# A DLRM cross tower on one core: another order of the first two tiles, and two more pairs split in the last five steps

## Chip, cores and metric

The kernel runs on one core of a Trainium2 chip, in one launch. The metric is the device time of an execution in microseconds (us). The kernel before took 889.71 us in the median of 3 runs (886.52 to 889.82). Its inputs are dense features (512 x 16), ids (512 x 48), 48 embedding tables of 32 columns, and the weights of two cross layers and a small top network, all in fp32.

## The reference

What is computed, cut to what matters (B is 512 samples, F 48 features, K 32 embedding columns, C 128 outputs of a cross layer):

```python
e = stack([tbl_f[ids[:, f]] for f in range(48)], axis=1)   # (B, F, K)
x0 = transpose(e, (0, 2, 1))                               # (B, K, F)
xk = x0
for i, (W, b) in enumerate(((W0, b0), (W1, b1))):
    cross = einsum('bkf,bkg->bkfg', x0, xk).reshape(B, K, F * xk.shape[2])
    z = relu(cross @ W + b)                                # (B, K, 128)
    if i != 1:
        xk, direct = split(z, 2, axis=2)                   # 64 feed layer 1, 64 go out
    else:
        direct = z
    results.append(direct)
h = concatenate([concatenate(results, axis=2).sum(axis=1), dense_ctx], axis=1)   # (B, 208)
y = relu(relu(h @ W_top1 + b_top1) @ W_top2 + b_top2) @ W_top3
```

## The kernel before, in words

**Tiles.** The 512 x 32 pairs (sample, embedding column) are columns; a tile is 512 of them (16 samples by 32 columns), so there are 32 tiles. For a tile, GpSimd gathers the embedding rows (six indirect DMAs, `gather`, L418), TensorE transposes them (`transpose`, L461), ScalarE copies the result to SBUF (`take_x`, L673), and one DMA writes it to DRAM (`save_x`, L264). From there DMAs read it back several times over: `put_left` (L273) makes the left factors with 8 features repeated 16 times, `put_right_x` (L285) the right factors with 16 features repeated 8 times, and `double_x`, `put_left_mix` and `put_right_mix` the one mixed block. `take_right` (L695) copies a right factor from SBUF to one of four PSUM banks. Layer 1 takes its right factors in the same way from y, the first half of layer 0's output: `save_y` (L296), `put_right_y` (L300), `take_right`.

**Pairs.** The cross products of a tile are 17 pairs of chunks (128 products by 512 columns each): pairs 0 to 4 belong to layer 0 and pairs 5 to 16 to layer 1. VectorE multiplies a pair (L643 into a ring of eight slots `prod`, L634 into PSUM `pprod`), and TensorE multiplies it with the weights, adding up in `acc0` or `acc1`. A pair is of a kind, by `KIND`: **N** is multiplied in fp32 (L485, two matmuls); **P** and **D** are split: ScalarE rounds the product to fp32r (`high`, L704), GpSimd (P, L426) or VectorE (D, L648) subtracts that from the product (`low`), and TensorE makes six fp32r matmuls, four of the high half (L499, L500) and two of the low half (L510). **H** splits one chunk of the pair alone (L495 for the other). The halves lie in a ring of seven slots (`SPLIT_RING`).

**Steps.** Step s takes the five layer-0 pairs of tile s and the twelve layer-1 pairs of tile s - 1, in the order 0 to 16 on every engine; TensorE takes the low half of a pair two pairs after its high half (`LOW_LAG`). Each engine walks this order by itself and waits on semaphores, so what stands early in an engine's order holds up all that comes later on it. At fixed places in the order ScalarE has `relu1` of tile s - 2 (after pair 3, waits for TensorE's last low half of step s - 1), `relu0` (after pair 9), `take_x` (after pair 15) and the copies of the right factors (`ACT_RIGHT`, and `START_RIGHT` for tile 1). TensorE transposes tile s + 2 ahead of pair 13 of step s (`PE_ROWS`), and waits for all six gathers of that tile there. Pair 16 is an H up to step 27 and a P from step 28 (`RELIEF_UNTIL`).

**GpSimd's order** is written by `gathers_of_step`: the gathers that are due in a step are spread over its low halves.

```python
todo = [(n, j) for n in range(GATHERED_FIRST, TILES) for j in range(GATHERS)]
done = [min(len(todo), 2 * x if x < 2 else 6 * x + 2) for x in (s, s + 1)]
...
for n, j in enumerate(lows):
    for part, number in todo[len(todo) * n // len(lows):len(todo) * (n + 1) // len(lows)]:
```

**The start.** In step 0 pairs 1 and 4 are N and the other three are split. The right factors of tile 0 come by DMA and ScalarE like all others, and those of y for tile 0 go through DRAM. Sixteen matmuls without use, and four more ahead of each of pairs 1 to 4 (`WARM`, `WARM_MORE`), fill TensorE's waits.

Of the kernel before, what the change touches and what calls it, by code (L numbers as in the profile page):

```python
# [14 lines left out]
HID = C // 2  # L15
# [34 lines left out]
HURRY = NP0 - 1  # L50
assert KIND[RELIEF] == KIND[HURRY] == "P"
# [8 lines left out]
SPLIT = [j for j in range(NP) if KIND[j] != "N"]  # L60
NATIVE = [j for j in range(NP) if KIND[j] == "N" or j in (RELIEF, HURRY)]
PLAIN_FIRST = NATIVE + SPLIT
RING = 8
SPLIT_RING = 7
# [11 lines left out]
GATHER_BUFS = 6  # L76
GATHERED_FIRST = 4
# [12 lines left out]
START_RIGHT = {0: (0, 5), 1: (0, 6), 2: (1, 3), 3: (1, 2), 4: (1, 4), 5: (1, 4), 6: (1, 8), 7: (1, 8)}  # L90
START_ROWS_2 = (1, 5)
START_X_2 = (1, 6)
START_RELU0 = (1, 0)
WARM, WARM_MORE = 16, 4

def right_place(t, g):

    at, ahead = ACT_RIGHT[g]
    return START_RIGHT[g] if t == 1 else (t - ahead, at)  # L100

# [9 lines left out]
def relu0_place(t):  # L111
    return START_RELU0 if t == 0 else (t, ACT_RELU0)
# [13 lines left out]
ORDER = [(s, j) for s in range(TILES + 1) for j in range(NP) if present(s, j)]  # L126
# [15 lines left out]
def contraction_counts():  # L142

    counts = {}
    for n in range((TILES + 1) * NP + LOW_LAG):
        s, j = divmod(n, NP)
        if present(s, j) and kind(s, j) == "N":
            counts[s, j] = len(counts) + 1
        s, j = divmod(n - LOW_LAG, NP)
# [8 lines left out]
def build(nc, ids, bases, dense, table, w0_plain, w0_split, w1_plain, w1_split, b0, b1, wt1, bt1, wt2, bt2, wt3,  # L158
          out):
    with ExitStack() as ctx:  # L160
# [9 lines left out]
        N0N, N0S = (2 * sum(1 for j in kinds if j < NP0) for kinds in (NATIVE, SPLIT))  # L170
        N1N, N1S = (2 * sum(1 for j in kinds if j >= NP0) for kinds in (NATIVE, SPLIT))
# [13 lines left out]
        w_full = sb("w_full", [P, N0N + N1N, C], F32)  # L185
# [38 lines left out]
        x_doubled = sem("x_doubled")  # L224
        landed = [sem(f"landed{g}") for g in range(NG)]
# [79 lines left out]
        def _(sp):  # L305
# [35 lines left out]
            sp.wait_ge(right_in[1], 1)  # L341
# [5 lines left out]
            sp.wait_ge(right_in[3], 1)  # L347
            put_right_x(sp, 1, 3)
            sp.wait_ge(x_doubled, 16 * 2)
            sp.wait_ge(right_in[2], 1)  # L350
            for b in range(NBX):
                put_right_mix(sp, 1, b)
            for t in (0, 1):
                put_left(sp, t, NA - 1)

            for s in range(TILES):
                if s:
                    sp.wait_ge(y_ready, s + 1)
                    if s >= 2:
                        for g in range(NGX, NG):  # L360
                            sp.wait_ge(landed[g], 16 * (s - 1))
                    save_y(sp, s)
                sp.wait_ge(y_saved, 16 * (s + 1))
                for g in range(NGX, NG):
                    if s:
                        sp.wait_ge(right_in[g], s)
                    put_right_y(sp, s, g)
# [34 lines left out]
                sp.wait_ge(x_doubled, 16 * (t + 1))  # L402
# [10 lines left out]
        def _(pool):  # L413
# [38 lines left out]
        def _(pe):  # L452
            def transpose(t):
                pe.wait_ge(gathered[t], 16 * GATHERS)
                if t >= 2:
                    pe.wait_ge(multiplied, MULT[t - 2, LAST[6]] + 1 if t > 2 else MULT[1, LAST[2]] + 1)
# [22 lines left out]
            def contract_plain(s, j):  # L479
# [379 lines left out]
```

## Time and profile before

| | |
|---|---|
| median of 3 runs | 889.71 us |
| the profiled execution's own time | 888.48 us |
| its span, first to last instruction | 886.7 us |
| TensorE matmul busy | 855.8 us (97%) |
| VectorE busy | 816.5 us (92%) |
| GpSimd busy | 764.3 us (86%) |
| ScalarE busy | 614.2 us (69%) |
| share of TensorE in the chain that ended last | 90% |
| mean granted TensorE clock | 0.994 |

All times inside the profile are counted from the span's start. A row of the timeline gives an instruction's start, its length, its engine and line, what it writes and reads, how many like it were merged, and in brackets how long its engine had been idle before it and what ended that.
### The profile page before, as it was taken

Reading aid. Unit: us, or ns where it says so; the run is one execution under the profiler, and the core shown is the slowest. Engines: PE = TensorE matmul, PEld = TensorE weight load, DVE = VectorE, ACT = ScalarE, POOL = GpSimd, SP = SyncE. Lnnn points to the kernel's source line nnn. Section 1 sums busy time; section 2 is a strip of 40 time slices with the busy share of each in tenths; the row PEclk is TensorE's granted clock in tenths of the full one; section 3 lists DMA queues with packets and bytes.
Section 4 is the critical chain, followed back from the end, with each engine's and each line's share of the span. In section 5 each row is a group of like instructions: output and inputs, shape, how many; then the busy total and the mean of one; then the engine's idle time right before and its main releaser. Section 6 shows DMA issues by size and latency. Waiting matters only on the chain.

```text
span 886.7 us, 10230 instructions
## 1 busy us (share of the span) xinstructions
PE 855.8 (97%) x3051; PEld 570.9 (64%) x3051; DVE 816.5 (92%) x714; ACT 614.2 (69%) x777; POOL 764.3 (86%) x453
## 2 busy tenths in 40 slices
PE   3689999999999999999999999999999999999999
PEld 2456666666666666666666666666666666666664
DVE  3668999999999999999999999999999999999990
ACT  2366767777676877767677777767777777787752
POOL 6888999999999999999999999999999987777751
PEclk9899999999999999999999999999999999999999
DMA  6846768665765656566555666655565676556200
GB/s 209 229 130 184 193 183 213 194 186 155 190 170 150 163 165 191 160 178 184 150 158 157 191 164 178 181 167 149 150 186 166 178 186 163 154 148 169 54 1 0
DMA packets 105770, 143.58 MB, mean 162 GB/s; under 512 B 38369, under 2 KB 41697, under 8 KB 105266
## 3 DMA queue, kind: packets, MB, share of 16 engines
q1 hardware_dynamic: 98274, 138.75, 56.1%
q0 software_dynamic: 6144, 3.16, 2.3%
q10 hardware_dynamic: 1296, 1.02, 0.5%
q8 instruction: 24, 0.39, 0.2%
q14 instruction: 32, 0.26, 0.1%
HBM read 135.53 MB, written 10.49 MB: 165 GB/s over the span
## 4 chain that ended last, share of the span: by engine, by line
PE 90%; POOL 4%; DVE 2%; issue 2%; ACT 1%; DMA 0%; SPq 0%; ACTq 0%; DVEq 0%
PE acc L485 30%; PE acc L499 19%; PE acc L510 19%; PE acc L500 18%; POOL rows L418 3%; PE acc L495 3%; DVE prod L643 1%; POOL prod_lo L426 1%; PE right L557 1%; PE right L461 1%; DVE prod_lo L648 1%; DVE pprod L634 0%; PE acc L565 0%; PE pprod L565 0%; ACT prod_hi L704 0%
## 5 line engine op out<-in xcount | busy, mean ns | idle before, releaser
L426 POOL TENSOR_TENSOR prod_lo<-prod,prod_hi 128x1024 fp32r<-128x1024 f32 x255 | 579.0, 2284 | 65.6 <-ACT prod_hi L704 63.4
L643 DVE TENSOR_TENSOR prod<-right,left 128x1024 f32<-128x1024 f32 x416 | 490.4, 1217 | 32.1 <-ACT right L695 25.7
L499 PE MATMUL acc<-prod_hi,w_hi 128*128 128x512 f32 x739 | 309.1, 418 | 9.1 <-ACT prod_hi L704 7.1
L704 ACT CAST prod_hi<-prod 128x1024 fp32r<-128x1024 f32 x255 | 256.9, 1007 | 71.0 <-DVE prod L643 69.3
L485 PE MATMUL acc<-prod,w_full 128*128 128x512 f32 x644 | 303.8, 594 | 1.2 <-ACT z L727 1.2
L510 PE MATMUL acc<-prod_lo,w_hi 128*128 128x512 f32 x739 | 296.4, 480 | 2.7 <-POOL prod_lo L426 2.7
L500 PE MATMUL acc<-prod_hi,w_lo 128*128 128x512 f32 x739 | 291.3, 394 | 0.0
L418 POOL DMA_INDIRECT rows<-in_tables,idx x192 | 184.7, 962 | 36.5 <-issue 28.6
L510 PEld LDWEIGHTS acc<-prod_lo,w_hi 128*128 128x128 f32 x739 | 139.6, 189 | 91.8 <-issue 68.8
L485 PEld LDWEIGHTS acc<-prod,w_full 128*128 128x128 f32 x644 | 121.8, 189 | 92.7 <-issue 77.9
L499 PEld LDWEIGHTS acc<-prod_hi,w_hi 128*128 128x128 f32 x739 | 139.6, 189 | 61.5 <-issue 21.4
L500 PEld LDWEIGHTS acc<-prod_hi,w_lo 128*128 128x128 f32 x739 | 139.5, 189 | 34.6 <-issue 6.9
L695 ACT COPY right<-right_sb 128x512 f32<-128x512 f32 x256 | 150.3, 588 | 16.0 <-DMA right_sb<-x_dram 9.2
L634 DVE TENSOR_TENSOR pprod<-right,left 128x1024 f32<-128x1024 f32 x128 | 156.9, 1226 | 1.1
L648 DVE TENSOR_TENSOR prod_lo<-pprod,prod_hi 128x1024 fp32r<-128x1024 f32 x128 | 155.9, 1218 | 0.8
L704 ACT CAST prod_hi<-pprod 128x1024 fp32r<-128x1024 f32 x128 | 129.5, 1011 | 5.7 <-DVE pprod L634 2.3
L727 ACT ACTIVATE z<-acc,bias 128x512 f32<-128x512 f32 x32 | 38.8, 1214 | 75.7 <-PE acc L510 75.7
L673 ACT COPY x_sb<-right 96x256 f32<-96x256 f32 x32 | 11.8, 368 | 54.1 <-PE right L461 54.1
L716 ACT ACTIVATE y<-acc,bias 64x512 f32<-64x512 f32 x32 | 21.9, 683 | 33.5 <-PE acc L510 33.5
L720 ACT ACTIVATE y<-acc,bias 64x512 f32<-64x512 f32 x32 | 39.4, 1232 | 0.8
L495 PE MATMUL acc<-prod,w_full 128*128 128x512 f32 x54 | 27.6, 592 | 0.0
L600 DVE TENSOR_REDUCE h_in<-z 128x32 f32<-128x1024 f32 x16 | 19.4, 1210 | 5.3 <-ACT z L727 5.3
(39 smaller groups left out, 118.4 us busy)
## 6 DMA issues: line engine op xcount, KB each, us to landing
left<-x_dram SPq DMA_DIRECT2D x190, 256.0 KB, 4.7
right_sb<-y_dram SPq DMA_DIRECT2D x128, 256.0 KB, 4.1
right_sb<-x_dram SPq DMA_DIRECT2D x95, 256.0 KB, 4.3
left<-x_dram SPq DMA_DIRECT2D x96, 80.0 KB
right_sb<-x_mix SPq DMA_DIRECT2D x96, 80.0 KB
y_dram<-y SPq DMA_DIRECT2D x31, 128.0 KB, 2.3
rows<-in_tables,idx POOLq DMA_INDIRECT x192, 3.9
x_mix<-x_dram SPq DMA_DIRECT2D x32, 96.0 KB
```

Of the source, the lines that this page charges most:

```text
L418: nc.gpsimd.indirect_dma_start(rows[:, n % GATHER_BUFS, j, :], None, table, bass.IndirectOffsetOnAxis(ap=idx[:, at:at + 1], axis=0)) \
L426: nc.gpsimd.tensor_tensor(prod_lo[:, n % SPLIT_RING, some], prod[:, RING_NO[s, j] % RING, some], prod_hi[:, n % SPLIT_RING, some].bitcast( ...
L485: last = nc.tensor.matmul(acc, w_full[:, 2 * n + e, :], prod[:, RING_NO[s, j] % RING, e, :], start=(j in (0, NP0) and e == 0), stop=(final ...
L495: nc.tensor.matmul(acc, w_full[:, 2 * NATIVE.index(j), :], prod[:, RING_NO[s, j] % RING, 0, :], start=(j in (0, NP0)), stop=False)
L499: nc.tensor.matmul(acc, w_hi[:, 2 * w + e, :], hi, start=(j in (0, NP0) and e == 0), stop=False)
L500: nc.tensor.matmul(acc, w_lo[:, 2 * w + e, :], hi, start=False, stop=False)
L510: last = nc.tensor.matmul(acc, w_hi[:, 2 * w + e, :], prod_lo[:, n % SPLIT_RING, e, :], start=False, stop=(final(s, j) and e == 1))
L634: nc.vector.tensor_tensor(pprod[:], r, two, ALU.mult).then_inc(multiplied, 1)
L643: nc.vector.tensor_tensor(prod[:, n % RING], r, two, ALU.mult).then_inc(multiplied, 1)
L648: nc.vector.tensor_tensor(prod_lo[:, n % SPLIT_RING], pprod[:], prod_hi[:, n % SPLIT_RING].bitcast(F32), ALU.subtract).then_inc(lo_by_dve, 1)
L695: nc.scalar.copy(right[:, bank, :], right_sb[:, g, :]).then_inc(right_in[g], 1)
L704: nc.scalar.copy(prod_hi[:, n % SPLIT_RING, some], src).then_inc(hi_ready, 1)
```

## The change

Three things are changed together.

**The first tiles.** All five pairs of step 0 are N. The right factors of tile 0, and y's right factors of tile 0, no longer go through DRAM and ScalarE: TensorE makes them with a matmul against a matrix of ones and zeros (`pick_x`, `pick_y`; the matrices come in by two more DMAs, x of tile 0 by one from DRAM). Step 1 runs in the order `STEP1`: tile 0's pairs 5 to 10 first, then tile 1's pairs 4, 0, 1, 2, 3, then 11 to 16. The low halves of the weights are made after step 0's products, and three matmuls without use stand in place of the 32. Tile 1 is transposed ahead of pair 1 of step 0, ScalarE copies tile 1's right factors at other places (`START_RIGHT`), and the last part of tile 0's left factors is issued behind tile 1's `save_x` and `double_x`.

**The last steps.** From step 28 on, pairs 5 and 12 are P in place of N (`EXTRA`).

**Buffers and gathers.** The ring of halves has six slots in place of seven, the gathers' ring five in place of six, three tiles are gathered ahead in place of four, and the spread of the others over the steps follows from that.

```diff
+EXTRA = [5, 12]
 def kind(s, j):
-    if j == HURRY and s == 0:
+    if s == 0:
         return "N"
-    return "H" if j == RELIEF and s < RELIEF_UNTIL else KIND[j]
+    if s < RELIEF_UNTIL:
+        return "H" if j == RELIEF else KIND[j]
+    return "P" if j in EXTRA else KIND[j]
...
-SPLIT_RING = 7
+SPLIT_RING = 6
...
-GATHER_BUFS = 6
-GATHERED_FIRST = 4
+GATHER_BUFS = 5
+GATHERED_FIRST = 3
...
-START_RIGHT = {0: (0, 5), 1: (0, 6), 2: (1, 3), 3: (1, 2), 4: (1, 4), 5: (1, 4), 6: (1, 8), 7: (1, 8)}
-START_ROWS_2 = (1, 5)
-START_RELU0 = (1, 0)
-WARM, WARM_MORE = 16, 4
+STEP1 = [5, 6, 7, 8, 9, 10, 4, 0, 1, 2, 3, 11, 12, 13, 14, 15, 16]
+def at(n):
+    s, j = divmod(n, NP)
+    return (s, STEP1[j]) if s == 1 else (s, j)
+START_RIGHT = {(1, 3): (1, 6), (1, 0): (1, 8), (1, 2): (1, 9), (1, 1): (1, 10), (2, 0): (1, 13), (2, 1): (1, 14)}
+START_ROWS = {1: (0, 1), 2: (1, 5)}
+START_RELU0 = {0: (0, NP0), 1: (1, 14)}
+PICKED = {2: (0, 3), NGX: (1, 5), NGX + 1: (1, 5), NGX + 2: (1, 1), NGX + 3: (1, 1)}
+WARM = 3
...
 def gathers_of_step(s):
     todo = [(n, j) for n in range(GATHERED_FIRST, TILES) for j in range(GATHERS)]
-    done = [min(len(todo), 2 * x if x < 2 else 6 * x + 2) for x in (s, s + 1)]
+    done = [min(len(todo), 6 * x - 1) if x else 0 for x in (s, s + 1)]
...
             sp.wait_ge(x_saved, 16)
-            put_right_x(sp, 0, 0)
+            sp.dma_start(x_first, x_dram[0]).then_inc(x_first_in, 16)
             put_left(sp, 0, 1)
             put_left(sp, 0, 3)
-            double_x(sp, 0)
             put_left(sp, 0, 4)
-            put_right_x(sp, 0, 3)
...
+            def pick_x(g):
+                if BANK[g] == ROWS_BANK:
+                    pe.wait_ge(x_stored, 2)
+                nc.tensor.matmul(right[:, BANK[g], :], x_picks[:, g, :], x_first, start=True, stop=True) \
+                    .then_inc(right_in[g], 1)
+            def pick_y(g):
+                pe.wait_ge(y_ready, 1)
+                pe.wait_ge(multiplied, MULT[0 if g < NGX + 2 else 1, LAST[g - NGX]] + 1)
...
+                nc.tensor.matmul(right[:, BANK[g], :], y_picks[:, g - NGX, :], y[0:HID, 0, :], start=True, stop=True) \
+                    .then_inc(right_in[g], 1)
...
             for n in range((TILES + 1) * NP + DVE_LATE):
-                s, j = divmod(n, NP)
+                s, j = at(n)
+                if n == NP:
+                    low_weights()
+                    dve.wait_ge(w_los, 2)
```

**GpSimd, from step 28 to the end** (DMA rows are gathers, TENSOR_TENSOR rows low halves; the row of 128x512 is pair 16 of step 27). Before:

```order
L418 DMA rows<-in_tables,idx 128x32
L426 TENSOR_TENSOR prod_lo<-prod,prod_hi 128x1024 [waits hi_ready] x2
L418 DMA rows<-in_tables,idx 128x32
L426 TENSOR_TENSOR prod_lo<-prod,prod_hi 128x512 [waits hi_ready]
L426 TENSOR_TENSOR prod_lo<-prod,prod_hi 128x1024 [waits hi_ready] x37
```

And now, from low halves 11 and 12 of step 28 on:

```order
L442 TENSOR_TENSOR prod_lo<-prod,prod_hi 128x1024 [waits hi_ready] x2
L434 DMA rows<-in_tables,idx 128x32
L442 TENSOR_TENSOR prod_lo<-prod,prod_hi 128x1024 [waits hi_ready]
L434 DMA rows<-in_tables,idx 128x32
L442 TENSOR_TENSOR prod_lo<-prod,prod_hi 128x1024 [waits hi_ready] x10
L434 DMA rows<-in_tables,idx 128x32
L442 TENSOR_TENSOR prod_lo<-prod,prod_hi 128x1024 [waits hi_ready] x28
```

Before, no gather is left in step 28 or later. Now step 28 has six gathers among its ten low halves, and a seventh, the last of tile 31, stands behind ten more: the last low half of step 28 and nine of step 29, pair 13's included.

**TensorE, step 29, ahead of pair 13**, where it transposes tile 31 (the rows of L461 and L479). Before:

```order
L485 MATMUL acc<-prod,w_full 128x512 [waits multiplied]
L485 MATMUL acc<-prod,w_full 128x512
L510 MATMUL acc<-prod_lo,w_hi 128x512 [waits lo_by_dve]
L510 MATMUL acc<-prod_lo,w_hi 128x512
L461 MATMUL right<-ident,rows 96x128 [waits multiplied,gathered31]
```

And now:

```order
L521 MATMUL acc<-prod_hi,w_hi 128x512
L522 MATMUL acc<-prod_hi,w_lo 128x512
L532 MATMUL acc<-prod_lo,w_hi 128x512 [waits lo_by_dve]
L532 MATMUL acc<-prod_lo,w_hi 128x512
L479 MATMUL right<-ident,rows 96x128 [waits multiplied,gathered31]
L479 MATMUL right<-ident,rows 96x128
L521 MATMUL acc<-prod_hi,w_hi 128x512 [waits hi_ready]
```

The place and its wait for the six gathers of tile 31 are as before; what stands ahead of it, pair 12, is now split.

**ScalarE, the first instructions of step 1.** Before, from the rounding of pair 2 on:

```order
L704 CAST prod_hi<-prod 128x1024 [waits multiplied]
L695 COPY right<-right_sb 128x512 [waits multiplied,landed3]
L704 CAST prod_hi<-pprod 128x1024 [waits multiplied]
L695 COPY right<-right_sb 128x512 [waits multiplied,x_stored,landed2]
L704 CAST prod_hi<-prod 128x1024 [waits multiplied]
L695 COPY right<-right_sb 128x512 [waits multiplied,landed4]
```

And now, from tile 0's `relu0` on:

```order
L754 ACTIVATE y<-acc,bias 64x512 [waits contracted]
L758 ACTIVATE y<-acc,bias 64x32x16
L742 CAST prod_hi<-prod 128x1024 [waits multiplied]
L712 COPY x_sb<-right 96x256 [waits x_saved,transposed]
L733 COPY right<-right_sb 128x512 [waits multiplied,landed3]
L742 CAST prod_hi<-pprod 128x1024 [waits multiplied]
L742 CAST prod_hi<-prod 128x1024 [waits multiplied]
```

Now the copy of tile 1's right factor 3 (which waits for its transfer, `landed3`) stands behind the rounding of pair 6 and ahead of that of pair 7.

## Rows read from the trace of the kernel before

**Rows 1.** The page: busy time of TensorE and `relu0`'s first half (group line).

```profile
PE 855.8 (97%) x3051; PEld 570.9 (64%) x3051; DVE 816.5 (92%) x714; ACT 614.2 (69%) x777; POOL 764.3 (86%) x453
L716 ACT ACTIVATE y<-acc,bias 64x512 f32<-64x512 f32 x32 | 21.9, 683 | 33.5 <-PE acc L510 33.5
```

**Rows 2.** Timeline of TensorE, step 32: what its pairs cost.

```profile
836.02 1.88 PE L485 MATMUL acc<-prod,w_full 128*128 128x512 f32 x4
...
838.20 0.40 PE L499 MATMUL acc<-prod_hi,w_hi 128*128 128x512 f32 x1
...
839.13 0.63 PE L510 MATMUL acc<-prod_lo,w_hi 128*128 128x512 f32 x2
839.59 0.40 PE L499 MATMUL acc<-prod_hi,w_hi 128*128 128x512 f32 x1
```

**Rows 3.** Timelines: transfers of tiles 0 and 1, and those who wait for them.

```profile
15.68 0.33 SPq L264 DMA_DIRECT2D x_dram<-x_sb  x1
...
17.62 0.63 SPq L285 DMA_DIRECT2D right_sb<-x_dram  x1
...
25.12 2.36 DVE L643 TENSOR_TENSOR prod<-right,left 128x1024 f32<-128x1024 f32 x2 [0.96 <-DMA left<-x_dram]
...
30.79 0.71 SPq L269 DMA_DIRECT2D x_mix<-x_dram  x1
...
35.56 0.59 ACT L695 COPY right<-right_sb 128x512 f32<-128x512 f32 x1 [2.07 <-DMA right_sb<-x_dram]
...
41.72 1.23 DVE L643 TENSOR_TENSOR prod<-right,left 128x1024 f32<-128x1024 f32 x1 [1.30 <-DMA left<-x_dram]
```

**Rows 4.** TensorE's wait in step 1; stretches: busy per engine, clock, DMA share, GB/s.

```profile
47.07 0.47 PE L499 MATMUL acc<-prod_hi,w_hi 128*128 128x512 f32 x1 [1.96 <-issue]
...
4.00:8.00 4.00, 0.74 (x4) 0.17 (x2) 3.33 (x5) 0.00 (x0) 3.06 (x4) 1.00 1.00 386
...
36.00:40.00 4.00, 2.60 (x6) 2.15 (x7) 2.04 (x2) 1.58 (x3) 3.84 (x3) 0.68 0.98 267
...
44.00:48.00 4.00, 2.04 (x9) 1.34 (x8) 0.08 (x1) 2.80 (x4) 3.54 (x3) 0.96 0.57 142
48.00:52.00 4.00, 4.00 (x9) 2.02 (x8) 1.22 (x1) 2.69 (x5) 3.35 (x3) 0.61 0.66 183
```

**Rows 5.** Timelines: a weight difference on VectorE; TensorE after step 1's last low half.

```profile
21.82 2.35 DVE L597 TENSOR_TENSOR w_lo<-prod,w_hi 128x2048 fp32r<-128x2048 f32 x1 [3.71 <-ACT w_hi L738]
...
80.39 0.40 PE L499 MATMUL acc<-prod_hi,w_hi 128*128 128x512 f32 x1
```

**Rows 6.** Timeline of GpSimd: a gather between low halves; low halves, steps 28, 32.

```profile
735.02 0.96 POOL L418 DMA_INDIRECT rows<-in_tables,idx  x1 [0.16 <-issue]
...
752.28 7.11 POOL L426 TENSOR_TENSOR prod_lo<-prod,prod_hi 128x1024 fp32r<-128x1024 f32 x3 [3.31 <-ACT prod_hi L704]
...
864.84 2.36 POOL L426 TENSOR_TENSOR prod_lo<-prod,prod_hi 128x1024 fp32r<-128x1024 f32 x1 [0.99 <-ACT prod_hi L704]
```

**Rows 7.** The gathers' line (L418): issue to landing; timeline of TensorE, tile 31's transposes.

```profile
DMA to landing us min/median/max: 2.2/3.9/6.3
...
791.81 0.38 PE L461 MATMUL right<-ident,rows 128*96 128x128 f32 x2
```

**Rows 8.** Timeline of ScalarE: `relu1` in steps 30, 31; step 32's rounding after it.

```profile
801.21 1.23 ACT L727 ACTIVATE z<-acc,bias 128x512 f32<-128x512 f32 x1 [2.08 <-PE acc L510]
...
826.52 1.24 ACT L727 ACTIVATE z<-acc,bias 128x512 f32<-128x512 f32 x1 [2.00 <-PE acc L510]
...
850.77 1.04 ACT L704 CAST prod_hi<-prod 128x1024 fp32r<-128x1024 f32 x1
```

**Rows 9.** Step 27: TensorE's low half 0, ScalarE's pair 8; step 32: pair 5.

```profile
725.15 0.63 PE L510 MATMUL acc<-prod_lo,w_hi 128*128 128x512 f32 x2
...
729.27 1.06 ACT L704 CAST prod_hi<-prod 128x1024 fp32r<-128x1024 f32 x1
...
850.41 1.99 PE L485 MATMUL acc<-prod,w_full 128*128 128x512 f32 x4 [1.21 <-ACT z L727]
```

More of the change, by code:

```diff
@@ L123, in present @@
     return 0 <= s <= TILES and not (s == 0 and j >= NP0) and not (s == TILES and j < NP0)
-ORDER = [(s, j) for s in range(TILES + 1) for j in range(NP) if present(s, j)]
+ORDER = [x for x in map(at, range((TILES + 1) * NP)) if present(*x)]
 def numbered(kinds):
@@ L155, with build @@
 DONE = contraction_counts()
-def build(nc, ids, bases, dense, table, w0_plain, w0_split, w1_plain, w1_split, b0, b1, wt1, bt1, wt2, bt2, wt3,
-          out):
+def build(nc, ids, bases, dense, table, w0_both, w1_plain, w1_split, b0, b1, wt1, bt1, wt2, bt2, wt3,
+          picks, out):
     with ExitStack() as ctx:
@@ L439, in _ @@
             for s in range(TILES + 1):
-                lows = [j for j in range(NP) if kind(s, j) in "PH" and present(s, j)]
+                turns = [at(s * NP + n) for n in range(NP)]
+                lows = [j for _, j in turns if kind(s, j) in "PH" and present(s, j)]
                 todo = gathers_of_step(s)
@@ L443, in _ @@
                     for part, number in todo[len(todo) * n // len(lows):len(todo) * (n + 1) // len(lows)]:
-                        if s:
-                            gather(part, number)
+                        gather(part, number)
                     low(s, j)
-                if s == 0:
+                if not lows:
                     for part, number in todo:
@@ L463, in transpose, with starts @@
                 last.then_inc(transposed, 1)
+            def starts(s, j):
+                return j == NP0 or j == next(x for x in (STEP1 if s == 1 else range(NP)) if x < NP0)
             def begin(s, j):
-                if j == 0 and s >= 1:
+                if starts(s, j) and j < NP0 and s >= 1:
                     pe.wait_ge(y_ready, s)
@@ L482, in contract_plain @@
                 pe.wait_ge(multiplied, MULT[s, j] + 1)
-                n = NATIVE.index(j)
+                n = PLAIN.index(j)
                 for e in range(2):
                     last = nc.tensor.matmul(acc, w_full[:, 2 * n + e, :], prod[:, RING_NO[s, j] % RING, e, :],
-                                            start=(j in (0, NP0) and e == 0), stop=(final(s, j) and e == 1))
+                                            start=(starts(s, j) and e == 0), stop=(final(s, j) and e == 1))
                 last.then_inc(contracted, 1)
@@ L494, in contract_high @@
                 if kind(s, j) == "H":
-                    nc.tensor.matmul(acc, w_full[:, 2 * NATIVE.index(j), :], prod[:, RING_NO[s, j] % RING, 0, :],
-                                     start=(j in (0, NP0)), stop=False)
+                    nc.tensor.matmul(acc, w_full[:, 2 * PLAIN.index(j), :], prod[:, RING_NO[s, j] % RING, 0, :],
+                                     start=starts(s, j), stop=False)
                 for e in chunks(s, j):
                     hi = prod_hi[:, n % SPLIT_RING, e, :]
-                    nc.tensor.matmul(acc, w_hi[:, 2 * w + e, :], hi, start=(j in (0, NP0) and e == 0), stop=False)
+                    nc.tensor.matmul(acc, w_hi[:, 2 * w + e, :], hi, start=(starts(s, j) and e == 0), stop=False)
                     nc.tensor.matmul(acc, w_lo[:, 2 * w + e, :], hi, start=False, stop=False)
@@ L818, in layer1_weights, with pick_matrices @@
     return laid
+def pick_matrices():
+    picks = np.zeros((HID, 2, NG // 2, P), np.float32)
+    for g, (of, b) in enumerate(RIGHT):
+        for p in range(P):
+            if b != "mix":
+                picks[V * b + p // U, int(of == "y"), g % NGX, p] = 1.0
+            elif mix_features(p):
+                picks[mix_features(p)[1], 0, g, p] = 1.0
+    return picks.reshape(HID, 2, NG // 2 * P)
 def laid_indices(ids, rows):
```

179 lines of the change are left out of this document (85 added, 94 removed).

## The prediction

> **What bounds the kernel now.** The page comes first: TensorE has matmuls under way for 97% of the span [rows 1], and the chain that ended last lies on it for 90%. So a change counts where it takes work or waits off TensorE, and costs where it adds a wait there. Next come the timelines of the two ends, which the change touches. In the middle TensorE stands still nowhere, and what is early there gains nothing.
>
> The price of a pair is read from step 32 [rows 2]. A split pair's high half takes 839.13 - 838.20 = 0.93 us and a low half 839.59 - 839.13 = 0.46 us, together 1.39. A pair in fp32 and the low half behind it take 838.20 - 836.02 = 2.18, so the pair alone takes 1.72, and one fp32 matmul 0.86.
>
> **The middle costs nothing.** The ring of six halves makes the rounding of a pair wait for the low half six before it. Of the twelve in step 27 the nearest is pair 8's: low half 0 is done at 725.15 + 0.46 = 725.6, and pair 8 is rounded from 729.27 on [rows 9], 3.6 us later. A tile's last gather now goes out early in the step whose pair 13 needs it, ten pairs or some 15 us ahead; the slowest gather took 6.3 us to land [rows 7]. These two are covered, except at the very end.
>
> **The end: the last gather stands in the wrong place.** With three tiles gathered ahead there are 174 gathers left, five in step 0 and six in each of steps 1 to 28, so that one is left for step 29. The planner's formula puts a lone gather ahead of the *last* low half of its step. It is the sixth of tile 31, and TensorE transposes tile 31 ahead of pair 13 of step 29. GpSimd takes its order one by one, so this transpose now waits for the low half of pair 13 and all before it.
>
> When is GpSimd there? In step 28 it waits 3.31 us for ScalarE's rounding of pair 4 and starts at 752.28 [rows 6]. That rounding stands behind `relu1`, which waits for TensorE's end of step 27, so it moves with the program as a whole and not with this change. From there 17 low halves lie ahead of the last gather: 4, 5, 6, 8, 11, 12, 13, 16 of step 28, and 0, 2, 4, 5, 6, 8, 11, 12, 13 of step 29. They take 7.11 / 3 = 2.37 us each, 40.3 together. Five gathers of step 28 lie between them at 0.96 + 0.16 = 1.12, so 5.6. GpSimd reaches the last gather at 752.28 + 45.9 = 798.2 and issues it at 798.3; a gather lands after 3.9 us in the median [rows 7], at 802.2. Before, TensorE transposed tile 31 at 791.81 [rows 7]. That is **10.4 us late** (8.7 to 12.8 with the quickest and the slowest landing). TensorE's gain from four or so cheaper pairs up to there is swallowed by this wait, and so are its shorter waits for GpSimd in step 28.
>
> While TensorE waits, ScalarE comes to `take_x` of tile 31 and waits too, and behind it the roundings of pair 16 and of step 30. These need some 3 us after the transpose and TensorE has 5 us of work in hand there, so this adds nothing. The stop will lower TensorE's clock: a wait of 1.96 us in step 1 was followed by a granted clock of 0.96 and then 0.61 in two stretches of 4 us [rows 4], between its levels of 2.4 and 1.2 GHz, a loss of 4 x (0.04 + 0.39) = **1.7 us**.
>
> **The two split pairs gain nothing.** On TensorE each should save 1.72 - 1.39 = 0.33 us. Between two `relu1` a late step took 826.52 - 801.21 = 25.3 us [rows 8]. In steps 30 and 31 ScalarE's rounding of pair 4 ends some 2.4 us after TensorE's last low half of the step before; GpSimd then makes low halves 4, 5 and 6 one after another, until 2.4 + 3 x 2.37 = 9.5. TensorE comes to low half 6 after seven high and five low halves, 7 x 0.93 + 5 x 0.46 = 8.8, and waits 0.7: the 0.66 of a step are gone. In step 32 pair 5 started at 850.41 as soon as acc1 was free [rows 9]. Now it needs its rounding, which takes the place that the next one had, from 850.77 to 851.8 [rows 8]; it starts 1.4 us later, and two cheaper pairs give 0.66 back: **0.7 us** lost.
>
> Here a rule speaks against the change: the Trainium skill ("Perfetto Trace Analysis", Optimizing Scalar/DVE Operations) warns that GpSimd and VectorE share a read port of SBUF, so that moving work between them may not help. The low half at 864.84, when VectorE had nothing left to multiply, took 2.36 us, against 2.37 beside VectorE's products [rows 6], so the row shows no such loss. The skill's "SBUF — State Buffer" (Who interferes with whom) says that VectorE operations with at most one input in SBUF don't contend, and that is what VectorE runs here, with its other input in PSUM.
>
> **The start.** A transfer's landing can be read from tile 1. From the issue at 30.79 on, its transfers land in order: the first right factor is there for ScalarE at 35.56, the fifth part of left for VectorE at 41.72 [rows 3]. In units of 256 KB the first has 1.4 units up to its own end, the second 7.4; so a unit takes 1.03 us, and the first landing 3.3 us on top. Tile 0 fits: 17.62 + 3.3 + 4 x 1.03 = 25.0, and its first product starts at 25.12 [rows 3].
>
> Now tile 0's first left parts have some 2.8 units ahead in place of 4 (x itself 0.4, the two parts, and what goes beside them of a third): first product at 23.8, TensorE's first pair at 25.05. Step 0 is five fp32 pairs, one pick and one transpose, 8.6 + 0.9 + 0.4, plus one fall of the clock, 1.7, as TensorE had waited about 2 us: its end is 36.6. `relu0` (0.68 [rows 1]) and a pick bring y's factor to 38.3. Meanwhile VectorE makes product 4 once the mixed factor is picked, behind three pairs (33.2), until 34.4, and then the low weights, 3584 columns at 2.35 us per 2048 [rows 5], 4.2 us, until 38.6. Products 5 and 6 (2.4), a rounding (1.0) and high half 6 (0.9) follow, until 43.0.
>
> Then a new wait: ScalarE rounds pair 7 only after its copy of tile 1's right factor 3. Tile 1 is transposed behind pair 0, by 28.6, copied (0.4) and saved, which took 17.62 - 15.68 = 1.9 for tile 0 [rows 3]: 31.0. From there to that factor's end lie 10.3 units, so it lands at 31.0 + 3.3 + 10.6 = 44.9. The copy and the rounding take 1.65, high half 7 starts at 46.6, and the clock has fallen once more, 1.7. From high half 7 to step 1's last low half TensorE has eleven high halves (10.2), eleven low (5.1), five fp32 pairs (8.6), the H pair and its low half (1.6), two picks (1.7), one transpose: 27.3. The sum is 75.6, against 80.39 before [rows 5]: **4.8 us early**. With the DMA share near 1 [rows 4] I take the landing by the slow rows; the bounds are 0 (a further wait, for y's right factors of tile 1) and 12.
>
> **Sum.** 888.48 + 10.4 + 1.7 + 0.7 - 4.8 = **896.5 us**. The profiled execution lies 1.2 us below the median of the three runs, 889.71; I leave that as noise.
>
> **Rivals.** *The start runs free* (not slower): if tile 1's right factor 3 lands by 39.6, ScalarE never waits for it, and if the clock holds, TensorE goes from 25.05 to step 1's last low half without a stop longer than those for VectorE's weights, at 68.6, 11.8 early; 889.5. For it: the weights came in at 386 GB/s. Against it: the factors' own traffic ran at 267 [rows 4]. Chance 0.20. *The last gather is cheap*: if GpSimd were not behind when step 29 begins, only the landing would be paid, some 5 us with 1.7 and 0.7: 891. Against it speak the five gathers in rows that I have priced; 0.06. *The start gains nothing*, by a further wait in step 1 or 2: 901.3; 0.12. *GpSimd and VectorE shut one another out* in the last steps: 17 low halves behind an operation of 1.2 us each, 20 us more: 917; rows 6 speak against it; 0.02. *The smaller rings bind in the middle*, which the 3.6 us speak against: over 902; 0.03. What is left, 0.57, is the forecast, from 892 to 900.
>
> **How the numbers follow.** About 0.5% or 4.4 us is what a measurement of this kernel can tell from no change: 885.3 and 894.2 are the limits. Some 0.17 of the forecast lies below 894.2, and nearly all of the first two rivals between the limits: 0.39 for the same, 0.05 faster, 0.56 slower. The range of 887 to 902 leaves out the first rival's lower part and the last two.
>
> **What would show it.** In the trace after: one idle time of TensorE of 7 us or so ahead of the transpose of tile 31, ended by the gather; GpSimd without a pause from the rounding of pair 4 in step 28 up to it; steps 30 and 31 still about 25.3 us apart; step 1 ending near 75.6 with ScalarE's copy waiting for a transfer near 45. If the transpose of tile 31 does not wait, the forecast is wrong; if step 1 ends near 68, the first rival is right.

## The result, and the profile after

| | before | the change |
|---|---|---|
| median | 888.66 us (4 runs) | 898.29 us (4 runs, 897.50 to 899.46) |
| the profiled execution's own time | 888.48 us | 897.67 us |
| its span | 886.7 us | 895.9 us |
| mean granted clock | 0.994 | 0.989 |

The ratio on record is 1.0119 [1.0106, 1.0131], slower by 1.2%; the two medians alone give 1.0108. The forecast was 896.5 us, 887 to 902. The two profiled executions differ by 9.2 us, and this is explained first.

`relu1` stands at one place of every step and starts when TensorE has ended the step before it, so the distance between two of its starts is the length of a step (the last one ends with the kernel's last pair). Timeline of ScalarE after, `relu1` in step 2, in steps 28 to 32 and at the end:

```profile
75.49 1.25 ACT L765 ACTIVATE z<-acc,bias 128x512 f32<-128x512 f32 x1 [1.58 <-PE acc L532]
...
744.26 1.24 ACT L765 ACTIVATE z<-acc,bias 128x512 f32<-128x512 f32 x1 [2.27 <-PE acc L532]
773.91 1.23 ACT L765 ACTIVATE z<-acc,bias 128x512 f32<-128x512 f32 x1 [3.75 <-PE acc L532]
808.32 1.22 ACT L765 ACTIVATE z<-acc,bias 128x512 f32<-128x512 f32 x1 [5.72 <-PE acc L532]
833.67 1.23 ACT L765 ACTIVATE z<-acc,bias 128x512 f32<-128x512 f32 x1 [1.96 <-PE acc L532]
856.40 1.13 ACT L765 ACTIVATE z<-acc,bias 128x512 f32<-128x512 f32 x1 [3.79 <-PE acc L532]
878.17 1.15 ACT L765 ACTIVATE z<-acc,bias 128x512 f32<-128x512 f32 x1 [5.28 <-PE acc L532]
```

The first of these stood at 81.18 before and the second at 750.13. So the start gains 5.7 us, and 5.9 are there at step 28. From there to the end the kernel takes 878.17 - 744.26 = 133.9 us, against 118.8 before: 15.1 us lost. The loss lies in steps 28 (4.1), 29 (8.9) and 32 (2.0); steps 30 and 31 took 25.35 and 22.73, as before [rows 8].

**Step 29, the last gather.** Timeline of GpSimd after, from low half 4 of step 28 to the last gather:

```profile
746.43 2.41 POOL L442 TENSOR_TENSOR prod_lo<-prod,prod_hi 128x1024 fp32r<-128x1024 f32 x1 [1.58 <-ACT prod_hi L742]
...
776.08 9.47 POOL L442 TENSOR_TENSOR prod_lo<-prod,prod_hi 128x1024 fp32r<-128x1024 f32 x4 [0.16 <-ACT prod_hi L742]
786.08 7.06 POOL L442 TENSOR_TENSOR prod_lo<-prod,prod_hi 128x1024 fp32r<-128x1024 f32 x3 [0.53 <-ACT prod_hi L742]
793.29 0.96 POOL L434 DMA_INDIRECT rows<-in_tables,idx  x1
```

Timeline of TensorE after, around the transposes of tile 31 (the bracket: how long it had been idle, and what ended that):

```profile
789.00 0.39 PE L522 MATMUL acc<-prod_hi,w_lo 128*128 128x512 f32 x1
789.22 0.61 PE L532 MATMUL acc<-prod_lo,w_hi 128*128 128x512 f32 x2
795.71 0.67 PE L479 MATMUL right<-ident,rows 128*96 128x128 f32 x2 [5.88 <-DMA rows<-in_tables,idx]
796.03 0.78 PE L521 MATMUL acc<-prod_hi,w_hi 128*128 128x512 f32 x1
796.61 0.63 PE L522 MATMUL acc<-prod_hi,w_lo 128*128 128x512 f32 x1
797.03 0.63 PE L521 MATMUL acc<-prod_hi,w_hi 128*128 128x512 f32 x1
```

GpSimd waits for ScalarE in these 47 us only for 0.16 and 0.53 us and comes to the gather at 793.29; the rows are there 2.4 us later, and TensorE has stood 5.88 us. Behind the wait an fp32r matmul takes 0.42 us, where it took 0.22 ahead of it. The transpose is 795.71 - (791.81 - 5.87) = 9.8 us later than the start alone would have it [rows 7].

**Step 28, low halves.** Timeline of TensorE after, two waits for GpSimd and the fp32 pair behind the second, which takes 1.91 us up to the next row (1.31 us for the same in step 32, from 873.93 to 875.24):

```profile
752.45 0.73 PE L532 MATMUL acc<-prod_lo,w_hi 128*128 128x512 f32 x2 [0.58 <-POOL prod_lo L442]
...
755.97 0.73 PE L532 MATMUL acc<-prod_lo,w_hi 128*128 128x512 f32 x2 [1.86 <-POOL prod_lo L442]
756.54 2.91 PE L507 MATMUL acc<-prod,w_full 128*128 128x512 f32 x4
758.45 1.84 PE L532 MATMUL acc<-prod_lo,w_hi 128*128 128x512 f32 x2
```

**Step 32.** Timelines after: TensorE's first pair waits 2.77 us, where it waited 1.21 before [rows 9], and ScalarE has `relu1`, a copy and then the rounding of pair 5 in that time (the rounding's row holds two):

```profile
859.13 0.47 PE L521 MATMUL acc<-prod_hi,w_hi 128*128 128x512 f32 x1 [2.77 <-ACT prod_hi L742]
...
857.34 0.68 ACT L733 COPY right<-right_sb 128x512 f32<-128x512 f32 x1
857.95 1.99 ACT L742 CAST prod_hi<-prod 128x1024 fp32r<-128x1024 f32 x2
```

**The start.** Timelines after: TensorE's first pair, `relu0` of tile 0 (it ends step 0), ScalarE's wait for tile 1's right factor 3, high half 7 behind it, and the first matmul after step 1's last low half:

```profile
24.88 1.95 PE L507 MATMUL acc<-prod,w_full 128*128 128x512 f32 x4 [0.76 <-DVE prod L678]
...
35.21 0.68 ACT L754 ACTIVATE y<-acc,bias 64x512 f32<-64x512 f32 x1 [7.70 <-PE acc L507]
...
43.23 0.59 ACT L733 COPY right<-right_sb 128x512 f32<-128x512 f32 x1 [2.23 <-DMA right_sb<-x_dram]
...
44.82 0.79 PE L521 MATMUL acc<-prod_hi,w_hi 128*128 128x512 f32 x1 [2.95 <-ACT prod_hi L742]
...
75.29 0.39 PE L521 MATMUL acc<-prod_hi,w_hi 128*128 128x512 f32 x1
```

Stretches after (PE, PEld, DVE, ACT and POOL busy, the granted clock, DMA share, GB/s): step 1 behind high half 7, step 28 behind its second wait, VectorE and GpSimd side by side in step 29 while TensorE comes to its wait for the gather, what follows that wait, and step 32.

```profile
44.00:48.00 4.00, 3.18 (x8) 2.51 (x9) 3.17 (x3) 3.40 (x5) 2.39 (x2) 0.50 0.21 44
48.00:52.00 4.00, 4.00 (x10) 2.29 (x9) 4.00 (x5) 2.75 (x4) 3.24 (x3) 0.66 0.66 209
...
756.00:760.00 4.00, 4.00 (x8) 2.17 (x9) 4.00 (x5) 2.52 (x4) 3.83 (x3) 0.66 0.97 258
...
788.00:792.00 4.00, 1.84 (x9) 1.18 (x7) 4.00 (x4) 1.98 (x2) 4.00 (x3) 1.00 0.42 103
...
796.00:800.00 4.00, 4.00 (x11) 3.15 (x10) 1.16 (x2) 3.58 (x6) 2.19 (x1) 0.50 0.15 25
800.00:804.00 4.00, 4.00 (x12) 2.58 (x11) 3.58 (x4) 2.16 (x3) 4.00 (x3) 0.80 0.80 245
...
860.00:864.00 4.00, 4.00 (x12) 3.08 (x12) 2.98 (x4) 2.88 (x5) 4.00 (x3) 0.62 0.00 0
```

### The profile page after: what moved, and what is told of

It reads as the page before. It is cut to its first block, busy times and chain, and to the rows that moved or that the text cites. A ratio compares the mean times of both kernels' runs of the same rounds, so it can differ in the third digit from the quotient of the medians.

```text
span 895.9 us, 10236 instructions
## 1 busy us (share of the span) xinstructions
PE 861.1 (96%) x3055; PEld 572.7 (64%) x3055; DVE 815.9 (91%) x712; ACT 616.3 (69%) x776; POOL 782.6 (87%) x461
## 4 chain that ended last, share of the span: by engine, by line
PE 88%; POOL 4%; DMA 3%; issue 2%; ACT 1%; DVE 1%; SPq 1%; ACTq 0%; DVEq 0%
PE acc L507 28%; PE acc L521 18%; PE acc L532 18%; PE acc L522 18%; POOL prod_lo L442 3%; PE acc L517 2%; ACT prod_hi L742 1%; DMA rows<-in_tables,idx 1%; PE right L479 1%; PE right L591 1%; POOL rows L434 1%; DMA right_sb<-x_dram 1%; DVE prod L678 1%; DMA left<-x_dram 0%; DMA x_dram<-x_sb 0%
## 5 line engine op out<-in xcount | busy, mean ns | idle before, releaser
L442 POOL TENSOR_TENSOR prod_lo<-prod,prod_hi 128x1024 fp32r<-128x1024 f32 (+1 forms) x263 | 597.8, 2289 | 56.6 <-ACT prod_hi L742 54.5
L521 PE MATMUL acc<-prod_hi,w_hi 128*128 128x512 f32 x753 | 315.8, 419 | 5.9 <-ACT prod_hi L742 5.9
L742 ACT CAST prod_hi<-prod 128x1024 fp32r<-128x1024 f32 (+1 forms) x263 | 264.9, 1010 | 66.8 <-DVE prod L678 66.4
L522 PE MATMUL acc<-prod_hi,w_lo 128*128 128x512 f32 x753 | 298.5, 396 | 0.0
L507 PE MATMUL acc<-prod,w_full 128*128 128x512 f32 x616 | 291.1, 595 | 1.0 <-DVE prod L678 1.0
L521 PEld LDWEIGHTS acc<-prod_hi,w_hi 128*128 128x128 f32 x753 | 143.4, 190 | 58.6 <-issue 17.3
L507 PEld LDWEIGHTS acc<-prod,w_full 128*128 128x128 f32 x616 | 116.5, 190 | 91.4 <-issue 78.8
L522 PEld LDWEIGHTS acc<-prod_hi,w_lo 128*128 128x128 f32 x753 | 143.3, 190 | 35.4 <-issue 6.5
L733 ACT COPY right<-right_sb 128x512 f32<-128x512 f32 x248 | 146.2, 590 | 3.0 <-DMA right_sb<-x_dram 2.2
L712 ACT COPY x_sb<-right 96x256 f32<-96x256 f32 x32 | 11.8, 369 | 65.9 <-PE right L479 62.4
L479 PE MATMUL right<-ident,rows 128*96 128x128 f32 x64 | 12.8, 283 | 17.0 <-DMA rows<-in_tables,idx 17.0
L517 PE MATMUL acc<-prod,w_full 128*128 128x512 f32 x54 | 27.5, 592 | 0.0
```

Of the source, the lines that this page charges most:

```text
L442: nc.gpsimd.tensor_tensor(prod_lo[:, n % SPLIT_RING, some], prod[:, RING_NO[s, j] % RING, some], prod_hi[:, n % SPLIT_RING, some].bitcast( ...
L517: nc.tensor.matmul(acc, w_full[:, 2 * PLAIN.index(j), :], prod[:, RING_NO[s, j] % RING, 0, :], start=starts(s, j), stop=False)
L521: nc.tensor.matmul(acc, w_hi[:, 2 * w + e, :], hi, start=(starts(s, j) and e == 0), stop=False)
L522: nc.tensor.matmul(acc, w_lo[:, 2 * w + e, :], hi, start=False, stop=False)
L733: nc.scalar.copy(right[:, bank, :], right_sb[:, g, :]).then_inc(right_in[g], 1)
L742: nc.scalar.copy(prod_hi[:, n % SPLIT_RING, some], src).then_inc(hi_ready, 1)
```

## The experiments

Each was timed against the kernel before on the same chip (medians of that one 888.2 to 889.2 us). Lengths of steps are distances between the starts of `relu1` in the profiled execution.

| kernel | median (lowest to highest), us | ratio to before | first `relu1` | step 28 | 29 | 30 | 31 | 32 |
|---|---|---|---|---|---|---|---|---|
| before | | | 81.18 | 25.53 | 25.55 | 25.31 | 22.71 | 19.74 |
| the change | 898.29 (897.50 to 899.46) | 1.0119 [1.0106, 1.0131] | 75.49 | 29.65 | 34.41 | 25.35 | 22.73 | 21.77 |
| 1 gather early | 891.22 (889.52 to 893.19) | 1.0028 [1.0017, 1.0040] | 77.60 | 28.67 | 27.50 | 25.36 | 22.75 | 20.87 |
| 2 no more split pairs | 887.21 (885.74 to 888.43) | 0.9979 [0.9970, 0.9988] | 76.82 | 25.53 | 28.85 | 25.30 | 22.67 | 19.72 |
| 3 both | 883.19 (882.82 to 883.82) | 0.9937 [0.9924, 0.9950] | 76.12 | 25.55 | 25.56 | 25.32 | 22.70 | 19.71 |
| 4 TensorE kept busy | 896.17 (893.45 to 897.22) | 1.0085 [1.0070, 1.0099] | 75.62 | 28.71 | 31.85 | 25.36 | 22.73 | 20.86 |
| 5 copy later, on 3 | 878.73 (877.61 to 879.01) | 0.9889 [0.9874, 0.9904] | 71.41 | 25.54 | 25.57 | 25.31 | 22.70 | 19.71 |
| 6 split from step 29, on 1 | 886.08 (884.33 to 887.12) | 0.9972 [0.9962, 0.9982] | 77.84 | 25.56 | 25.66 | 25.39 | 22.71 | 20.88 |
| 7 pair 12 alone, on 6 | 882.80 (881.36 to 882.93) | 0.9935 [0.9923, 0.9948] | 75.75 | 25.54 | 25.21 | 24.92 | 22.32 | 19.34 |
| 8 gathers done by step 27 | 885.71 (884.25 to 887.03) | 0.9968 [0.9956, 0.9981] | 76.76 | 25.62 | 25.65 | 25.37 | 22.72 | 21.67 |
| 9 copy later, pair 12 | 877.69 (876.58 to 879.03) | 0.9871 [0.9853, 0.9888] | 73.43 | 25.53 | 25.20 | 24.92 | 22.31 | 19.34 |
| 10 copy later, pair 5 | 882.85 (881.28 to 883.46) | 0.9931 [0.9917, 0.9946] | 70.49 | 25.55 | 26.02 | 25.76 | 23.13 | 23.41 |

**1. The last gather early.**

```diff
                 todo = gathers_of_step(s)
+                if lows and len(todo) == 1:
+                    gather(*todo.pop())
                 for n, j in enumerate(lows):
```

> The changed kernel with one instruction moved: the last gather of tile 31 goes out ahead of the first low half of step 29 in place of the last. Theory A (the wait for the gather is one part of three: step 28 has lost 3.9 us already to GpSimd's low halves, which stay): the 5.9 us of waiting ahead of tile 31's transpose and the 2.6 us of low clock behind it go, the 3.9 us of step 28 and the 2.0 of step 32 stay; some 889 us. Theory B (as the forecast had it, the waits of step 28 are part of the same delay and go with it): 12 us come back, some 886. Theory C (GpSimd is so far behind in step 29 that TensorE stops for a low half instead): above 893.

Measured: 891.22 us, 7.1 under the change. The gather no longer holds anything up, but it gives back only half of what the change loses against experiment 3, and B falls. Step 28 stays long, as A had it, and step 29 is still 2 us too long by C's mechanism. Timeline of TensorE, its waits for GpSimd in steps 28 and 29, and tile 31's transposes without one:

```profile
753.73 0.72 PE L534 MATMUL acc<-prod_lo,w_hi 128*128 128x512 f32 x2 [0.57 <-POOL prod_lo L442]
757.25 0.73 PE L534 MATMUL acc<-prod_lo,w_hi 128*128 128x512 f32 x2 [1.86 <-POOL prod_lo L442]
769.00 0.72 PE L534 MATMUL acc<-prod_lo,w_hi 128*128 128x512 f32 x2 [0.48 <-POOL prod_lo L442]
776.08 0.73 PE L534 MATMUL acc<-prod_lo,w_hi 128*128 128x512 f32 x2 [0.94 <-POOL prod_lo L442]
783.16 0.72 PE L534 MATMUL acc<-prod_lo,w_hi 128*128 128x512 f32 x2 [0.33 <-POOL prod_lo L442]
785.51 0.73 PE L534 MATMUL acc<-prod_lo,w_hi 128*128 128x512 f32 x2 [0.69 <-POOL prod_lo L442]
...
791.92 0.38 PE L481 MATMUL right<-ident,rows 128*96 128x128 f32 x2
```

**2. No more split pairs; 3. both edits.** The edit of 2; 3 has that of 1 as well:

```diff
-EXTRA = [5, 12]
+EXTRA = []
```

> The changed kernel without the two more split pairs; the last gather stays ahead of the last low half of step 29. Theory A (GpSimd is then not behind, and the gather is issued when low half 13 is made, some 3 to 5 us too late for the transpose): TensorE waits 3.2 to 4.7 us there and its clock falls; 5 to 7 us of loss against a start that is 5.9 early, some 888 to 889 us, and nothing lost in steps 28 and 32. Theory B (the gather alone makes the loss, the split pairs none): 896, hardly below the changed kernel.

> Both edits: no more split pairs, and the last gather ahead of the first low half of step 29. What is left of the change is the start, the six slots and the ring of five gathers. Theory A (these cost nothing in the middle and the start gives 5.9 us to the end): some 5.9 under the kernel before on the same chip, 882.8 us. Theory B (what is early at the start is lost somewhere later, whatever stands at the end): within 2 us of the kernel before.

Measured: 887.21 and 883.19 us. In 2 GpSimd issues the gather 5.2 us earlier than in the change, and TensorE waits 3.10 us (rows of its GpSimd and TensorE):

```profile
788.10 0.96 POOL L434 DMA_INDIRECT rows<-in_tables,idx  x1 [0.16 <-issue]
...
790.56 0.46 PE L479 MATMUL right<-ident,rows 128*96 128x128 f32 x2 [3.10 <-DMA rows<-in_tables,idx]
790.78 0.48 PE L521 MATMUL acc<-prod_hi,w_hi 128*128 128x512 f32 x1
791.09 0.40 PE L522 MATMUL acc<-prod_hi,w_lo 128*128 128x512 f32 x1
791.32 0.39 PE L521 MATMUL acc<-prod_hi,w_hi 128*128 128x512 f32 x1
```

The matmuls behind it run at 0.23 us each: the clock did not fall here, though the expected 888 to 889 us had counted on it. In 3 steps 28 to 32 are those of before within 0.03 us, and from the first `relu1` to that of step 28 it takes 744.88 - 76.12 = 668.8 us, before 750.13 - 81.18 = 669.0. So the six slots and the ring of five cost nothing, and the start's gain reaches the end: 5.7 us by the medians (5.1 at the first `relu1` of the profiled execution). Against 3 the split pairs alone cost 8.0 us (1), the late gather alone 4.0 (2), and both together 15.1, by the medians; by steps 28 to 32 of the profiled executions it is 6.3, 3.2 and 15.1. So the two causes together cost 3 to 5.5 us more than one by one. With the pairs GpSimd comes later to the gather, and TensorE waits 5.88 us in place of 3.10; behind that wait, and in steps 28 and 32, the change also had falls of the clock that the profiled executions of 1 and 2 had not. How the rest is shared between the two is not shown.

**4. TensorE kept busy in the wait.**

```diff
-                pe.wait_ge(gathered[t], 16 * GATHERS)
...
+                if t == TILES - 1:
+                    for _ in range(6):
+                        nc.tensor.matmul(right[:, ROWS_BANK, :], ident[:], w_full[:, 0:4, :], start=True, stop=True)
+                pe.wait_ge(gathered[t], 16 * GATHERS)
```

> The changed kernel with six matmuls of no use (fp32, about 0.86 us each) that TensorE makes while it waits for the gather of tile 31, just ahead of the transpose. The wait is filled and not shortened. Theory A (the stop lowers the granted clock, and that costs 2.6 us of the 9 of this place): the transpose still comes at about 795.7, no half clock behind it, and the time is 2 to 3 us under the changed kernel's. Theory B (the low clock is hidden behind another engine, or comes for another reason): no difference beyond 1 us.

Measured: 896.17 us, 2.1 under the change. Timeline of TensorE: the filled wait, the transposes, and matmuls of 0.24 us behind them:

```profile
789.60 5.31 PE L478 MATMUL right<-w_full,ident 128*128 128x512 f32 x12
795.10 0.47 PE L482 MATMUL right<-ident,rows 128*96 128x128 f32 x2 [0.19 <-DMA rows<-in_tables,idx]
795.32 0.48 PE L524 MATMUL acc<-prod_hi,w_hi 128*128 128x512 f32 x1
795.63 0.40 PE L525 MATMUL acc<-prod_hi,w_lo 128*128 128x512 f32 x1
795.87 0.39 PE L524 MATMUL acc<-prod_hi,w_hi 128*128 128x512 f32 x1
```

Step 29 is 34.41 - 31.85 = 2.56 us shorter, which is A. (This profiled execution is also short in steps 28 and 32, by 0.9 us each, where the edit changes nothing; see the last section.)

**5. The start: ScalarE's copy behind the rounding of pair 8**, on top of 3:

```diff
-START_RIGHT = {(1, 3): (1, 6), (1, 0): (1, 8), ...
+START_RIGHT = {(1, 3): (1, 8), (1, 0): (1, 8), ...
```

> The version with the last gather early and no more split pairs, and one thing in the start: ScalarE copies tile 1's right factor 3 behind the rounding of pair 8 of step 1 in place of pair 6's. In the version before it ScalarE waited 3.2 us for that transfer and TensorE 3.9 behind it, and the clock fell. Theory A (this wait and the clock that falls after it are lost time of the start): TensorE no longer stops ahead of pair 7, and step 1 ends 2.5 to 6 us earlier; 877 to 881 us. Theory B (the factor is needed soon afterwards by the next pairs in any case, or y's next factors end the same wait later): the time stays within 1 us of 883.2.

Measured: 878.73 us, 4.5 under 3. TensorE's wait of 3.91 us ahead of pair 7 in 3 is gone (the longest behind high half 6 of step 1 is 0.47 us), the mean granted clock is 1.000, and the first `relu1` stands at 71.41: A.

**6. Split pairs from step 29 on; 8. all gathers done by step 27.** The edits (6 has that of 1 as well):

```diff
-    return "P" if j in EXTRA else KIND[j]
+    return "P" if j in EXTRA and s > RELIEF_UNTIL else KIND[j]
...
-GATHER_BUFS = 5
+GATHER_BUFS = 6
...
-    done = [min(len(todo), 6 * x - 1) if x else 0 for x in (s, s + 1)]
+    done = [min(len(todo), 6 * x + 6) if x else 0 for x in (s, s + 1)]
```

> Last gather early, and the two more pairs split from step 29 on in place of step 28. Theory A (the split pairs cost 3 us in step 28 because GpSimd has six gathers there beside ten low halves; steps 29 to 31 have none and gain nothing; step 32 loses 1.1 us, 2.0 if the clock falls there): 884 to 885.5 us, with steps 29 and 30 at 25.3 to 25.6 us. Theory B (the order of the low halves costs time in the first step with ten of them, whatever else GpSimd does): the 3 to 5 us move to step 29; 887 or more. Theory C (each split pair brings its 0.33 us once GpSimd keeps up): 881 to 882.

> The changed kernel with both split pairs from step 28 on, but all gathers done by step 27: seven more of them stand in step 0 and the gathers' ring has six slots again. Theory A (step 28 is lost because ten low halves and six gathers are more than GpSimd does in a step, 30.3 us against 25.5): steps 28 to 31 take 25.3 to 25.6 us, only step 32 loses 1.1 to 2.0; 884 to 885.5 us. Theory B (low halves 4, 5 and 6 in a row cost it): step 28 still takes 28 us or more; 887 or more. A slower start, by GpSimd's longer row of gathers in step 0, would show in the first end of layer 1, at 76 us.

Measured: 886.08 and 885.71 us, a little over both ranges. The steps decide for A in both. In 8 steps 28 and 29, with ten low halves and no gather, took 25.62 and 25.65 us; in 6 step 28, with eight low halves and six gathers, took 25.56, and step 29, with ten low halves and one gather, 25.66. Only step 32 is longer, by 1.1 in 6 and 1.9 in 8. The rest lies in the start, where 6's first `relu1` came 1.7 us later than 3's.

**7, 9. Pair 12 alone, from step 29 on; 10. pair 5 alone.** `EXTRA = [12]` on 6; the same on 5 with the edit of 6; and `EXTRA = [5]` on the latter.

> As the last one, but with pair 12 alone split from step 29 on and pair 5 in fp32 as before. Theory A (pair 5 is what makes the gain go: it puts a third low half in a row behind the rounding of pair 4, and in step 32 a rounding ahead of TensorE's first pair): pair 12 alone gives 0.33 us in each of steps 29 to 32, 1.3 together; 881.9 us against 883.2 with neither. Theory B (any ninth low half on GpSimd is paid back by a wait for it): 883 or more.

> The new start with the copy behind pair 8, the last gather early, and pair 12 alone split from step 29 on. Theory A (the start and the end add up; pair 12 gave 1.5 us between the ends of the steps in the run with it): 1.5 us under the 878.7 without it, 877.2. Theory B (that difference was one between executions): 878.7 again.

> The same with pair 5 alone split from step 29 on. Theory A (pair 5 is what spoils the gain, by the three low halves in a row behind the rounding of pair 4 and by its rounding in step 32): steps 29 to 31 no shorter than 25.6, 25.3 and 22.7 us, step 32 about 1.1 us longer, 2.0 with a fall of the clock; 879.8 us or more. Theory B (pair 5 is as good as pair 12 where it stands alone, and only ten low halves are too many): 877.5 to 878.5, each step 29 to 31 0.33 us shorter.

Measured: 882.80, 877.69 and 882.85 us. Steps 29 to 32 are 0.35 to 0.40 us shorter with pair 12, the 0.33 of a cheaper pair, both times; by the medians alone, 0.4 and 1.0 us better than without, that could not be told. With pair 5 steps 29 to 32 are all longer. TensorE stands 0.39 us for low half 6 in steps 29 and 30, as forecast for the three low halves in a row. That is half of what 0.45 us more a step and the 0.33 not gained come to; the starts of the matmuls in step 30 show the whole of it. Low half 6 starts 0.77 us after the matmul ahead of it, where 0.23 is usual, and holds TensorE for 0.57 us in place of 0.46; two gaps ahead of it are 0.07 longer each. Together that is 0.79. In step 32 the wait of 2.77 us and a fall of the clock cost 3.7, more than the 2.0 expected, as the clock fell to its lower level for a whole stretch:

```profile
844.00:848.00 4.00, 4.00 (x11) 3.12 (x10) 3.20 (x3) 2.88 (x4) 4.00 (x3) 0.50 0.00 0
```

Number 9 is the best, 0.9871 [0.9853, 0.9888] of the kernel before.

## Why the prediction came out as it did, point by point

**Right in its main line.** The transpose of tile 31 waits for a gather that stands behind GpSimd's low halves, in the place and for the reason forecast, 9.8 us late against 10.4. GpSimd's work was priced well: its start was at 746.43, as 752.28 less the start's gain gives, and three low halves of step 29 took 7.06 us, 2.35 each, where VectorE and GpSimd were both busy all of the stretch from 788 to 792. So the rival of GpSimd and VectorE shutting one another out falls, and the rule of the Trainium skill's page "SBUF — State Buffer" (Who interferes with whom), that an operation of VectorE with at most one input in SBUF, outside its 2-port modes, doesn't contend with GpSimd, agrees with these 2.35 us. Steps 30 and 31 gained nothing, the middle cost nothing, and ScalarE waited in the start for right factor 3.

**The sizes.** Start 5.9 us in place of 4.8; the late transpose 9.8 for 10.4; the clock behind it 2.6 for 1.7; step 32 2.0 for 0.7. These give 8.5 us. The remaining 0.7 to the 9.2 measured is mostly low half 12, which now stands behind the transpose (0.46 us, left out of the sum). The misses have both signs, 1.7 us one way and 2.2 the other besides these 0.7, so that the sum came nearer than its terms did: in part that is luck.

- *The late transpose*: two misses that partly cancel. The landing of the gather, taken at the median of 3.9 us, took 2.4, 1.5 less; but GpSimd issued it at 793.29, 0.9 us later than forecast (798.3 - 5.87 = 792.4), 0.69 of them its two waits for ScalarE.
- *The clock*: the term was taken from a row with a wait of 1.96 us and came out at two thirds of what was paid. Behind the 5.88 us the clock was 0.50 and 0.80, and experiment 4 gives 2.56 us for it.
- *Step 32*: the rounding of pair 5 took the place of the next one, as forecast, 1.5 us behind the start of `relu1` as before. TensorE starts 859.13 - 857.95 = 1.2 us behind the rounding's start, where its 1.0 us alone had been counted, so it is 2.77 - 1.21 = 1.6 us late for 1.4; less 0.66 that is 0.9, and experiment 1, without a fall of the clock, measures 1.1. The fall, which the forecast had not counted at this place, adds 0.9.
- *The start*: step 0 was to hold one fall of the clock, and had none in this execution (`relu0` at 35.21, expected with the end of the step at 36.6); right factor 3 was there at 43.2 for 44.9. Then the fall behind high half 7 cost (48.00 - 44.82) x 0.50 + 4 x 0.34 = 3.0 us in place of 1.7, so that step 1 ended at 75.29, where 75.6 was forecast. `relu1` gained 0.6 us more, as it had come 0.8 us behind TensorE's end of step 1 before [rows 5] and now comes 0.2 behind it.

**Wrong: which cause weighs what.** The forecast laid the loss on the gather's place and costed the two split pairs at 0.7 us, with their waits in step 28 "swallowed". In the sum that holds, since GpSimd's backlog sets when the gather goes out. But the backlog is the pairs' own doing. With the gather out of the way (1 against 3) they still cost 8.0 us by the medians, 3.1 in step 28 and 1.9 in step 29 and 1.2 in step 32 by the step lengths; experiment 1's profiled execution was also 0.7 us later at step 28, and is 1.0 us faster than the median of its kernel. Ten low halves at 2.37 us and six gathers at 1.12 are 30.4 us of GpSimd in a step of 25.5; without the gathers (8) 23.7 fit. The rival of a cheap gather, 5 us with its landing, comes nearest to experiment 2: 3.1 us of wait, and no fall of the clock.

**What the start still held.** The rival in which it runs free asked for 11.8 us, and experiment 5 has 9.8 at the first `relu1`: the forecast's step, that ScalarE stands in front of a transfer with roundings behind it, was the right one, and moving one copy by two pairs took the wait away.

## What to carry to other kernels

An instruction that some other engine waits for belongs ahead of the work that can wait, in the order of the engine that issues it; the formula that spreads the gathers here puts a lone one last. Before work is moved to an engine, add up its whole order in the step where it is fullest (here gathers and low halves), not its average share. And choose what to move by where its result is needed: pair 12 gave 0.35 to 0.40 us a step, and pair 5, behind a serial place, lost 0.45 a step and 3.7 in the last, a fall of the clock included.

## What the hardware showed that was not expected

The granted clock did not fall at every wait of the same length. In step 32 TensorE waited 2.77 us for the same rounding in the change and in experiments 1, 4, 6, 8 and 10; in 1, 4 and 6 the clock stayed at its upper level, and step 32 took 20.86 to 20.88 us, where the change took 21.77 and 8 took 21.67. Stretches behind that wait in 1, and in 8:

```profile
852.00:856.00 4.00, 3.22 (x13) 2.33 (x14) 3.01 (x3) 4.00 (x6) 3.48 (x2) 1.00 0.00 0
856.00:860.00 4.00, 4.00 (x15) 2.40 (x14) 3.96 (x5) 2.68 (x4) 4.00 (x3) 1.00 0.02 4
```

```profile
848.00:852.00 4.00, 4.00 (x13) 3.13 (x13) 2.98 (x3) 3.33 (x5) 4.00 (x2) 0.65 0.00 0
```

The 1.86 us of step 28 were followed by 0.66 in the change and by 1.00 in 1, and 3.10 us in 2 by 1.00. The row of step 0's first pair is 3.39 to 3.75 us long in 1, 2, 4, 6 and 9 and 1.95 in the others; 9's first `relu1` came 2.0 us later than 5's. Executions of one kernel differ too: experiment 1's eleven took 889.52 to 893.19 us, with mean granted clocks from 0.994 to 0.990. So one profiled execution can differ from another by 1 or 2 us of clock in such a place, and the medians have to carry what is small. The Trainium skill ("TensorE: Matmul & The Clock Gate", What's actually happening) says of a kernel's first matmuls that how many of them run at the lower clock varies from run to run. The rows here show falls that come or stay away behind equal waits inside kernels that differ elsewhere; why, no run here shows.
